# One transformer stage with a factorisation: the sums over channels move to TensorE, and the half copies are divided anew

### What does this kernel compute?

```python
def nnmf_conv(x, w):
    wp = jnp.abs(w)
    wp = wp / jnp.maximum(wp.sum(axis=(1, 2, 3), keepdims=True), EPS)
    wt = transpose_kernel(wp, HEADS)
    x = x / jnp.maximum(x.sum(axis=1, keepdims=True), EPS)
    h = jnp.full((N, 96, 32, 32), 1.0 / 96)
    def step(h, _):
        recon = conv2d(h, wt, HEADS)            # 3x3, 6 groups of 16 channels
        nu = x / jnp.maximum(recon, EPS)
        h = h * conv2d(nu, wp, HEADS)
        h = h / jnp.maximum(h.sum(axis=1, keepdims=True), EPS)
        return (h, None)
    h, _ = lax.scan(step, h, None, length=25)
    return h
```

### What does the change do?

GpSimd no longer accumulates groups 0 to 3 of h into the tile `acc`. Instead TensorE sums all six groups straight from h. The filler changes from 9 pairs of half-width matmuls to 6 of full width. The 24 half copies of a slot are divided as four by VectorE, eight by ScalarE and twelve by DMA, where there were none, eight and sixteen. VectorE does two of the three subtractions for the low half of h and GpSimd one, where it was one and two. The order of work changes on all engines.

```diff
-        acc = [sb(f"acc{c}", [128, A_COLS]) for c in range(LANES)]
...
-                skew_h_part(sp, at(b, 2), 2, 1, 1); load_x2(sp, b); skew_nu_part(sp, at(b, 0), 0, 0, 1)
-                skew_nu_part(sp, at(b, 0), 0, 0, 0); skew_nu_part(sp, at(b, 0), 0, 1, 0); skew_nu_part(sp, at(b, 0), 0, 1, 1)
-                skew_nu_part(sp, at(b, 0), 1, 0, 0); skew_nu_part(sp, at(b, 0), 2, 0, 1); skew_nu_part(sp, at(b, 0), 1, 1, 1)
-                skew_nu_part(sp, at(b, 0), 1, 1, 0); skew_h_part(sp, at(b, 1), 0, 0, 1); skew_h_part(sp, at(b, 1), 1, 0, 0)
-                skew_h_part(sp, at(b, 1), 1, 0, 1); skew_h_part(sp, at(b, 1), 2, 0, 0); skew_nu_part(sp, at(b, 0), 2, 1, 1)
-                skew_nu_part(sp, at(b, 0), 2, 1, 0); skew_h_part(sp, at(b, 1), 2, 1, 0)
+                skew_nu_part(sp, at(b, 1), 0, 1, 1); skew_nu_part(sp, at(b, 1), 1, 1, 0); skew_nu_part(sp, at(b, 1), 1, 1, 1)
+                skew_h_part(sp, at(b, 2), 1, 0, 0); skew_h_part(sp, at(b, 2), 1, 0, 1); skew_h_part(sp, at(b, 2), 1, 1, 0)
+                skew_h_part(sp, at(b, 2), 2, 0, 0); skew_h_part(sp, at(b, 2), 2, 1, 1); load_x2(sp, b)
+                skew_nu_part(sp, at(b, 0), 0, 0, 1); skew_nu_part(sp, at(b, 0), 0, 0, 0); skew_nu_part(sp, at(b, 0), 1, 0, 0)
+                skew_nu_part(sp, at(b, 0), 1, 0, 1)
...
-            def add(e, i, g):
-                need(e, h_raw, 3 * i + g // 2 + 1)
-                if g > 1:
-                    need(e, summed, 3 * i + g - 1)
-                a, h = acc[lane(i)], hf[lane(i)]
-                e.tensor_tensor(a[:, :], (a[:, :] if g > 1 else h[:, 0, :]), h[:, g, :], ALU.add).then_inc(summed, 1)
-
             def step(b):
-                residual(pool, at(b, 0), 1); residual(pool, at(b, 0), 2); low(pool, at(b, 1), 0); low(pool, at(b, 1), 2)
-                add(pool, at(b, 0), 1); add(pool, at(b, 0), 2); add(pool, at(b, 0), 3)
+                residual(pool, at(b, 0), 0); residual(pool, at(b, 0), 2); low(pool, at(b, 1), 1)
...
+            def copy_nu_low(e, i, p, q):
+                rows, shift = (LOWER, UPPER)[q], (BLOCK_B, 0)[q]
+                need(e, nu_lo, 3 * i + p + 1)
+                e.activation(nk[lane(i)][rows, part(p, 1), 0:B_COLS - shift], ns[lane(i)][rows, part(p, 1), shift:], ACT.Copy).then_inc(part_copied[1][lane(i)][p], 16)
...
-                copy_h_high(act, at(b, 2), 0, 0); split(act, at(b, 2), 2); copy_h_low(act, at(b, 2), 0, 0); copy_h_low(act, at(b, 2), 0, 1)
-                copy_h_low(act, at(b, 2), 1, 0); copy_h_low(act, at(b, 2), 1, 1); copy_h_high(act, at(b, 2), 2, 1); logarithm(act, at(b, 0), 0)
-                nu_high(act, at(b, 0), 0); logarithm(act, at(b, 0), 1); nu_high(act, at(b, 0), 1); copy_nu_high(act, at(b, 0), 1, 1)
-                logarithm(act, at(b, 0), 2); nu_high(act, at(b, 0), 2); copy_nu_high(act, at(b, 0), 2, 0); split(act, at(b, 1), 0)
+                copy_h_high(act, at(b, 2), 0, 0); copy_h_high(act, at(b, 2), 0, 1); split(act, at(b, 2), 2); copy_h_high(act, at(b, 2), 2, 1)
+                copy_h_low(act, at(b, 2), 1, 1); copy_h_low(act, at(b, 2), 2, 0); logarithm(act, at(b, 0), 0); nu_high(act, at(b, 0), 0)
+                logarithm(act, at(b, 0), 1); nu_high(act, at(b, 0), 1); logarithm(act, at(b, 0), 2); copy_nu_low(act, at(b, 0), 0, 0)
+                nu_high(act, at(b, 0), 2); copy_nu_high(act, at(b, 0), 2, 0); copy_nu_high(act, at(b, 0), 2, 1); split(act, at(b, 1), 0)
...
+            def move_nu_low(e, i, p, q):
+                rows, shift = (LOWER, UPPER)[q], (BLOCK_B, 0)[q]
+                need(e, nu_lo, 3 * i + p + 1)
+                e.tensor_copy(nk[lane(i)][rows, part(p, 1), 0:B_COLS - shift], ns[lane(i)][rows, part(p, 1), shift:]).then_inc(part_copied[1][lane(i)][p], 16)
+
+
+            @only
+            def move_h_low(e, i, p, q):
+                rows, shift = (LOWER, UPPER)[q], (0, BLOCK_A)[q]
+                if not last(i):
+                    need(e, h_lo[p], i + 1)
+                    e.tensor_copy(hk[lane(i)][rows, part(p, 1), shift:shift + A_COLS], hs[lane(i)][rows, part(p, 1), 0:A_COLS]).then_inc(part_copied[1][lane(i)][p], 16)
...
-                nu_low(dve, at(b, 1), 2); low(dve, at(b, 2), 1); update(dve, at(b, 1), 1); weigh(dve, at(b, 0), 0)
-                weigh(dve, at(b, 0), 1); update(dve, at(b, 1), 2); residual(dve, at(b, 0), 0); nu_low(dve, at(b, 0), 0)
-                weigh(dve, at(b, 0), 2); invert_sum(dve, at(b, 1)); widen_inverse(dve, at(b, 1)); nu_low(dve, at(b, 0), 1)
-                normalise(dve, at(b, 1), 0); normalise(dve, at(b, 1), 1); update(dve, at(b, 0), 0); normalise(dve, at(b, 1), 2)
+                low(dve, at(b, 2), 0); move_h_low(dve, at(b, 2), 0, 1); move_h_low(dve, at(b, 2), 0, 0); nu_low(dve, at(b, 1), 2)
+                low(dve, at(b, 2), 2); weigh(dve, at(b, 0), 0); move_nu_low(dve, at(b, 1), 2, 0); move_nu_low(dve, at(b, 1), 2, 1)
+                weigh(dve, at(b, 0), 1); update(dve, at(b, 1), 1); update(dve, at(b, 1), 2); weigh(dve, at(b, 0), 2)
+                nu_low(dve, at(b, 0), 0); residual(dve, at(b, 0), 1); invert_sum(dve, at(b, 1)); widen_inverse(dve, at(b, 1))
+                nu_low(dve, at(b, 0), 1); normalise(dve, at(b, 1), 0); normalise(dve, at(b, 1), 1); update(dve, at(b, 0), 0)
+                normalise(dve, at(b, 1), 2)
...
-                    for q in (LOWER, UPPER):
-                        e.matmul(SPARE_SPREAD[q], w1[:, 0, 0, 0, q], ho.start_s[:, 0, :], start=True, stop=True, skip_group_check=True)
+                    e.matmul(SPARE_SPREAD, w1[:, 0, 0, 0, :], ho.start_s[:, 0, :], start=True, stop=True, skip_group_check=True)
...
-                need(e, summed, 3 * i + 3)
+                need(e, h_raw, 3 * i + 2)
                 e.sem_inc(go, 1)
-                for t in range(POS_TILES):
-                    e.matmul(SUMS[:, PIXELS * t:PIXELS * t + PIXELS], acc[lane(i)][:, 128 * t:128 * t + 128], blk[:, :], start=t == 0, stop=False, skip_group_check=True)
+                for g in range(4):
+                    for t in range(POS_TILES):
+                        e.matmul(SUMS[:, PIXELS * t:PIXELS * t + PIXELS], hf[lane(i)][:, g, 128 * t:128 * t + 128], blk[:, :], start=(g, t) == (0, 0), stop=False, skip_group_check=True)
...
-                recon_mm(pe, at(b, 0), 1, 1); corr_mm(pe, at(b, 1), 2, 1); recon_mm(pe, at(b, 0), 2, 0); sum_sofar(pe, at(b, 1))
-                recon_mm(pe, at(b, 0), 2, 1); sum_up(pe, at(b, 1)); fill(pe, at(b, 1), 9); spread_inverse(pe, at(b, 1))
+                recon_mm(pe, at(b, 0), 1, 1); recon_mm(pe, at(b, 0), 2, 0); corr_mm(pe, at(b, 1), 2, 1); recon_mm(pe, at(b, 0), 2, 1)
+                sum_sofar(pe, at(b, 1)); sum_up(pe, at(b, 1)); fill(pe, at(b, 1), 6); spread_inverse(pe, at(b, 1))
```

More of the change, by code:

```diff
@@ L216, in nnmf @@
         h_lo = [sem(f"h_lo{p}") for p in range(UNITS3)]
-        summed, total, s_inv, s_spread = map(sem, ("summed", "total", "s_inv", "s_spread"))
+        total, s_inv, s_spread = map(sem, ("total", "s_inv", "s_spread"))
         s_wide = sem("s_wide")
@@ L309, in low @@
                     e.tensor_tensor(hs[lane(i)][:, part(p, 1), 0:A_COLS], hf[lane(i)][:, unit(p), :], hs[lane(i)][:, part(p, 0), 0:A_COLS], ALU.subtract).then_inc(h_lo[p], 1)
-            @only
-            def add(e, i, g):
-                need(e, h_raw, 3 * i + g // 2 + 1)
-                if g > 1:
-                    need(e, summed, 3 * i + g - 1)
-                a, h = acc[lane(i)], hf[lane(i)]
-                e.tensor_tensor(a[:, :], (a[:, :] if g > 1 else h[:, 0, :]), h[:, g, :], ALU.add).then_inc(summed, 1)
             def step(b):
-                residual(pool, at(b, 0), 1); residual(pool, at(b, 0), 2); low(pool, at(b, 1), 0); low(pool, at(b, 1), 2)
-                add(pool, at(b, 0), 1); add(pool, at(b, 0), 2); add(pool, at(b, 0), 3)
+                residual(pool, at(b, 0), 0); residual(pool, at(b, 0), 2); low(pool, at(b, 1), 1)
             for b in range(SLOTS + DEPTH):
@@ L452, in low @@
                     e.tensor_tensor(hs[lane(i)][:, part(p, 1), 0:A_COLS], hf[lane(i)][:, unit(p), :], hs[lane(i)][:, part(p, 0), 0:A_COLS], ALU.subtract).then_inc(h_lo[p], 1)
-            def step(b):
-                nu_low(dve, at(b, 1), 2); low(dve, at(b, 2), 1); update(dve, at(b, 1), 1); weigh(dve, at(b, 0), 0)
-                weigh(dve, at(b, 0), 1); update(dve, at(b, 1), 2); residual(dve, at(b, 0), 0); nu_low(dve, at(b, 0), 0)
-                weigh(dve, at(b, 0), 2); invert_sum(dve, at(b, 1)); widen_inverse(dve, at(b, 1)); nu_low(dve, at(b, 0), 1)
-                normalise(dve, at(b, 1), 0); normalise(dve, at(b, 1), 1); update(dve, at(b, 0), 0); normalise(dve, at(b, 1), 2)
+            @only
+            def move_nu_low(e, i, p, q):
+                rows, shift = (LOWER, UPPER)[q], (BLOCK_B, 0)[q]
+                need(e, nu_lo, 3 * i + p + 1)
+                e.tensor_copy(nk[lane(i)][rows, part(p, 1), 0:B_COLS - shift], ns[lane(i)][rows, part(p, 1), shift:]).then_inc(part_copied[1][lane(i)][p], 16)
+            @only
```

(5 more changed lines are left out.)

### What did one profiled run look like?

The page is one execution under the profiler, slowest core; times in us unless marked ns, Lnnn a source line. Parts: engine busy times, 40 slices in busy tenths (PEclk is TensorE's granted clock), DMA queues, the critical chain, the costliest instruction groups (busy, mean ns, idle before and its releaser), DMA issues. The chain is left out here.

```text
span 1045.6 us, 26524 instructions; the slowest of 8 cores (1033.3 to 1045.6 us)
## 1 busy us (share of the span) xinstructions
PE 934.8 (89%) x10228; PEld 682.9 (65%) x10228; DVE 788.9 (75%) x1274; ACT 676.1 (65%) x1066; POOL 535.3 (51%) x488
## 2 busy tenths in 40 slices
PE   2799898989769989999999998999999999998897
PEld 1344344434467877777888887778888888887333
DVE  8765679887657877767787787778777787786577
ACT  1454444422348877868788887788788888884373
POOL 6644352521035655545566655556566666564056
PEclk9789898999989999989999999999999999998899
DMA  3222010022233433434344433333333333344301
GB/s 55 27 61 68 9 33 25 4 71 69 44 88 87 99 81 98 101 78 98 97 107 102 101 95 81 90 91 90 91 93 94 95 93 94 92 96 119 69 16 45
DMA packets 94716, 79.65 MB, mean 76 GB/s; under 512 B 32217, under 2 KB 90617, under 8 KB 94594
## 3 DMA queue, kind: packets, MB, share of 16 engines
q1 hardware_dynamic: 93730, 77.10, 30.8%
q10 hardware_dynamic: 864, 0.86, 0.4%
HBM read 7.48 MB, written 6.60 MB: 13 GB/s over the span
## 5 line engine op out<-in xcount | busy, mean ns | idle before, releaser
L302 POOL TENSOR_TENSOR nn_yw<-nn_yw,nn_ns 128x612 f32<-128x612 f32 x100 | 152.7, 1527 | 226.8 <-ACT nn_ns L340 226.8
L516 PE MATMUL nn_P<-nn_nk,ho_stage 128*64 128x256 f16 x1800 | 229.6, 275 | 36.8 <-issue 33.0
L498 PE MATMUL nn_P<-nn_hk,fw_w 128*64 128x288 f16 x1728 | 240.1, 288 | 2.1 <-issue 2.1
L517 PE MATMUL nn_P<-nn_ns,ho_stage 128*64 128x256 f16 x1800 | 232.9, 277 | 0.0
L516 PEld LDWEIGHTS nn_P<-nn_nk,ho_stage 128*64 128x64 f16 x1800 | 182.3, 110 | 72.4 <-issue 62.3
L497 PE MATMUL nn_P<-nn_hs,fw_w 128*64 128x256 f16 x1728 | 216.2, 274 | 6.9 <-DMA nn_hk<-nn_hs 3.1
L497 PEld LDWEIGHTS nn_P<-nn_hs,fw_w 128*64 128x64 f16 x1728 | 177.3, 110 | 20.2 <-issue 18.3
L498 PEld LDWEIGHTS nn_P<-nn_hk,fw_w 128*64 128x64 f16 x1728 | 181.7, 110 | 3.1 <-issue 1.5
L517 PEld LDWEIGHTS nn_P<-nn_ns,ho_stage 128*64 128x64 f16 x1800 | 181.4, 110 | 0.1
L334 ACT ACTIVATE nn_yy<-nn_yw 128x612 f32<-128x612 f32 x150 | 106.9, 712 | 98.4 <-DVE nn_yw L396 97.1
L309 POOL TENSOR_TENSOR nn_hs<-lo_hf,nn_hs 128x512 f16<-128x512 f32 x96 | 131.9, 1374 | 53.6 <-ACT nn_hs L347 53.5
(11 more groups left out here) (244 smaller groups left out, 1585.8 us busy)
## 6 DMA issues: line engine op xcount, KB each, us to landing
nn_nk<-nn_ns SPq DMA_DIRECT2D x250, 76.5 KB, 2.1
nn_nk<-nn_ns SPq DMA_DIRECT2D x250, 72.2 KB, 2.1
nn_hk<-nn_hs SPq DMA_DIRECT2D x144, 72.0 KB, 2.1
nn_hk<-nn_hs SPq DMA_DIRECT2D x144, 68.0 KB, 2.0
at_x<-in_x SPq DMA_DIRECT2D x4, 384.0 KB, 4.3
x_scratch<-ho_x SPq DMA_DIRECT2D x8, 192.0 KB, 2.5
lo_xt<-x_scratch SPq DMA_DIRECT2D x16, 96.0 KB, 2.2
h_scratch<-lo_hf SPq DMA_DIRECT2D x6, 256.0 KB, 2.3
```

The source lines that it names most:

```text
L302: e.tensor_tensor(y, y, ns[lane(i)][:, part(p, 0), :], ALU.mult).then_inc(nu_back[p], 1)
L498: mm = e.matmul(out[UPPER, :, rows_of(a)], w1[:, wp, a, g, UPPER], skewed, start=new, stop=False, skip_group_check=True)
L516: e.matmul(out[LOWER, :], w2[:, wp, a, g, LOWER], blocks(nk)[:, 0:AC, rows_of(a)], start=new, stop=False, skip_group_check=True)
L517: mm = e.matmul(out[UPPER, :], w2[:, wp, a, g, UPPER], blocks(ns)[:, 1:BC, rows_of(a)], start=new, stop=False, skip_group_check=True)
```

### How long did it take before?

| quantity | before |
|---|---|
| time, median of 3 runs | 1047.43 us (1044.29 to 1084.69) |
| time of the profiled execution | 1047.44 us |
| its span, slowest of 8 cores | 1045.6 us (1033.3 to 1045.6) |
| TensorE matmul busy | 934.8 us (89%) |
| VectorE busy | 788.9 us (75%) |
| ScalarE busy | 676.1 us (65%) |
| GpSimd busy | 535.3 us (51%) |
| granted clock of TensorE, mean of the core | 0.967 |
| DMA from SBUF to SBUF for the half copies | 788 |

### Did it help?

Change in run time: +12.8%.

The changed kernel took 1180.84 us (1178.91 to 1184.93, 4 runs), against 1046.12 us before (4 runs). Some runs of the kernel before show one die at a lower clock and are some per cent longer; ratios and their intervals are taken over the runs without that. The ratio is 1.128, with a 95% interval of 1.125 to 1.132. It is 135 us slower, or 2.7 us for each of the 50 slots.

What follows compares the result with a forecast made beforehand. TensorE's order of work and its waits were taken to set the pace. Per slot, plus 1.5 us for sums, minus 0.6, 0.8 and 0.2 us made about minus 0.1 us, minus 5 us over fifty: 1042 us, between 1012 and 1078 us.

Steps and rivals of the forecast that it cites:

- Its sum: TensorE's slot: added passes less shorter gap, earlier correction and fewer transfers, about minus 0.1 us, minus 5 us over fifty.
- late correction: TensorE correction starting 0.80 us late, read as waiting for DMA nu copies; VectorE makes them now: minus 0.8 us a slot.
- Sixteen passes for four: TensorE sums four groups instead of one accumulated tile: 2.1 us where 0.6 us, plus 1.5 us a slot.
- The stretch between the sums and the spread: TensorE's gap before the spread falls from 1.5 to 0.9 us, the reciprocal finding VectorE free: minus 0.6 us a slot.
- VectorE's copies take 0.25 us and fit: Four half copies on VectorE, assumed 0.25 us each; VectorE goes from 10.5 to 12.2 us a slot, under 13.3 us.
- the stated way to a slower kernel: VectorE copies cost 0.68 us each, like the subtraction; VectorE with waits needs 14.1 us a slot, about 1082 us.
- A further 0.2 us: Fewer transfers and a GpSimd rid of three additions give back 0.2 us a slot.
- TensorE's bare work in the new order: The faster side: a slot of 12.8 us, TensorE's work in the new order without waits, giving 1017 us.

Runs made afterwards that it cites:

- the kernel with the collision gone and the sums parted: Changed kernel, GpSimd's unit 2 residual waiting for VectorE's widening, sums of groups 0 and 1 moved between two reconstructions: 1074.22 us, ratio 1.028.
- 15-filler: Changed kernel with 15 filler matmuls ahead of the spread in place of 6: 1118.69 us in one run, ratio 1.065.
- 6-filler kernel: Changed kernel with sums of groups 1 to 3 left out, 12 passes remaining and still 6 fillers: 1059.32 us in one run, ratio 1.008.

### Why was the prediction wrong?

The prediction was 1042 us, between 1012 and 1078 us; the kernel took 1181 us. Its sum was minus 0.1 us a slot; measured were plus 2.7 us.

**The main cause** is that the change puts TensorE at its half-rate clock for a good third of the factorisation. The mean granted clock of the eight cores fell from 0.976 to 0.857. In the middle of that stage it was 0.81 to 0.82, where it had been 0.98 to 1.00, so of a slot of 16.2 us up to 0.18 times 16.2, or 2.9 us, is lost, a bound that counts idle time as well. The added passes cost 1.3 us beside it. The two together are more than 2.7 us, as the first is a bound and the shorter filler and late correction give something back; no run splits the sum exactly. Two things that stand one behind the other set the lower clock off. One is a row of 24 sum passes of 8 columns; the other is about 1 us of idle time behind it. Taking that idle time away (GpSimd waits for the widening) brought the kernel from 1180.8 to 1091.5 us and the clock to 0.920. Moving 8 of the same 24 passes between two reconstructions then raised the clock to 0.967; the time went from 3.7% to 2.8% over the kernel before on the same chip, a step hardly clear of noise. What is left, those 2.8%, no run took apart. Leaving 12 of the passes out of the changed kernel and filling the idle time gave 1026.5 us and a clock of 0.976.

Point by point:

- *Sixteen passes for four cost 1.5 us a slot.* This held nearly: the timeline shows 1.95 us for what took 0.61 us, 1.34 us more. The kernel before with this part alone took 1114.1 us, 62 us more, a part of which is a clock of 0.951 in place of 0.976.
- *The stretch between the sums and the spread shrinks from 1.5 to 0.9 us, as VectorE is free for the reciprocal.* This is the step that failed. VectorE was indeed free, but the stretch grew to 1.8 us in the slot read here (615.89 to 617.67 us), and on average filler and idle time came to 1.97 us a slot. Nor were there 0.6 us to gain: in the kernel before they came to 1.26 us a slot on average, and the one slot that the forecast read had 1.53 us. The widening behind the reciprocal took 1.39 us in place of 0.34 us, because GpSimd's residual of the third unit now starts in the same moment (616.08 against 616.22 us). The longer sums moved the widening to the start of that residual; in the kernel before it had met at most the residual's end. With 12 passes fewer it took 0.29 us, with nothing changed on GpSimd. The Trainium skill ("SBUF — State Buffer", section "SBUF: two separate sides") says that GpSimd and certain VectorE operations share one pair of ports under an exclusive lock, and that the loser blocks fully. The trace agrees: the widening ends 0.15 us after GpSimd does, in 48 of 50 slots.
- *The sum took every matmul at the full clock.* The sum has no term for the clock, which puts it at nothing without a reason, and this cost the most: up to 2.9 us a slot. The kernel before had a clock of 0.98 and 1.00 in the two halves of the stage, with 9 pairs of fillers that kept idle time before the spread under 0.1 us a slot. The change cut the filler, lengthened the stretch that it had to cover, and put all 24 passes in one row. The Trainium skill ("TensorE: Matmul & The Clock Gate", section "A second HAM failure mode: psum-queue depth-cycling") tells of a kernel whose clock goes back and forth because TensorE idles briefly between groups of matmuls. The runs agree: with most of the sums left out, filling the 0.8 us before the spread raised the clock from 0.920 to 0.976 and took the time from 0.8% over the kernel before to 1.9% under it. But idle time is not needed for a fall: in the slot read here the clock fell while the last sums ran, with no idle time in the 13 us before.
- *The late correction gains 0.8 us.* This term was mis-sized: the correction's idle time was 23.7 us in 44 slots, 0.54 us a slot, as the row had shown one slot and not an average one. It fell to nothing in the slowed kernel, but in the one with most of the sums left out and the idle time filled, at full clock, it was 0.33 us a slot. So at full pace the change gains some 0.2 us here.
- *VectorE's copies take 0.25 us and fit.* They took 0.29 and 0.30 us. VectorE's work came to 12.2 us a slot, as estimated, in the kernel with most of the sums left out and 12 fillers, and to 12.9 us in the changed one, with the widening's wait in it. So the stated way to a slower kernel, copies of 0.68 us, was not what happened.
- *A further 0.2 us from fewer transfers and from a GpSimd without additions.* No run shows this term by itself. With the additions gone and the sums on TensorE in the kernel before, the late correction waited 0.43 us a slot in place of 0.54 us.
- *All that is given back is 1.6 us a slot, and TensorE's bare work in the new order is 12.8 us.* TensorE had no such waits to give back: it was idle for 0.8 us a slot in all (590 less 553.4 us, in 44 slots), and the filler became shorter by less than 0.4 us. The bare work is 13.7 us by the forecast's own rows (12.6 plus 1.5 less 0.4); in the kernel with the collision gone and the sums parted TensorE was busy for 13.3 us a slot (559.5 us in 42 slots). So the forecast of 13.3 us a slot was too low even at full clock.

The order and the copies are worth something: with most of the sums left out and 12 fillers, the kernel took 1026.5 us, 1.9% under the one before (0.9% to 3.0%). The added passes would take more than that back even at full clock, by an estimate from their rows: 1.34 us a slot (1.95 less 0.61), or 67 us over fifty slots. How the clock weighs idle time against narrow passes stays open, and so does what it is in these passes that counts: they are narrow, in 32 bit, and each loads its own weights. With 12 passes and 0.8 us idle it was 0.920, with 24 parted passes and 0.4 us idle 0.967. A version with the collision gone, the passes parted and the idle time filled was not run.

### What carries over to other kernels?

Fillers ahead of a dependent matmul are part of the clock, not padding: when a change lengthens a stretch of narrow passes or idle time, look at the granted clock and price the matmuls behind it at half rate too. Place narrow passes between wide ones rather than in one row. Price a wait or a gap from its line's total over many slots: both that the forecast took from a single slot were too large (0.80 for 0.54 us, 1.53 for 1.26 us). When an operation moves in time on VectorE, look at what GpSimd runs in that moment; a wait put on the engine with slack took a collision away here, and 8% of the time with it.

### What did the runs show of the hardware that was not expected?

- A VectorE widening of 128x256 f32 from SBUF to SBUF takes 0.29 us alone and up to 1.47 us when a GpSimd multiplication of 128x612 f32 has started just before it: it ends 0.15 us after that one, whether it met its start or, as in the kernel before, its end.
- TensorE's granted clock fell from 1.00 to 0.50 at 615.51 us, while the last of 24 passes of 8 columns ran, with no idle time in the 13 us before. Breaking up the row of passes, with the same matmuls, raised the clock from 0.920 to 0.967.
- More matmuls made the kernel faster twice: 9 more a slot took the changed kernel from 12.8% to 6.5% over the kernel before, and 6 more took the one with 12 passes from 0.8% over it to 1.9% under it (one run each of the 15-filler and the 6-filler kernel).
- VectorE copies of 64x512 and 64x544 in 16 bit took 0.29 and 0.30 us, under half the time that ScalarE needed for copies of the same size and type (0.62 and 0.66 us).
